# Quads of heads in fp32, gathers by index, a moved bias and pooled PSUM banks in a four-stage attention and expert kernel

**Profile.** One profiled execution on the slowest core, in us unless ns is written; L12 is line 12 of the kernel. 1 busy time (PEld: TensorE's weight loads), 2 busy tenths in 40 slices (PEclk: granted clock), 3 DMA queues, 4 the chain that ended last, 5 costly groups with the idle time before them and its releaser, 6 DMA issues.

```text
span 241.4 us, 3827 instructions
## 1 busy us (share of the span) xinstructions
PE 209.6 (87%) x1154; PEld 151.7 (63%) x1154; DVE 151.5 (63%) x464; ACT 104.5 (43%) x283; POOL 54.5 (23%) x95
## 2 busy tenths in 40 slices
PE   0785569788866989997999979999999999999995
PEld 0574467465644766575765746777785768686664
DVE  4468855568573394388958368858984755473432
ACT  2000028355113284345774537675915722483330
POOL 1370200441050000022200441205122351223332
PEclk9955555897987575899999999999999999999999
DMA  6826279012122020000011001100000000000001
GB/s 187 301 77 197 86 224 337 4 57 76 37 65 78 23 53 16 0 3 1 1 37 33 0 0 37 34 0 3 22 0 0 4 1 22 0 3 0 0 0 43
DMA packets 17139, 12.45 MB, mean 52 GB/s; under 512 B 9024, under 2 KB 16416, under 8 KB 16992
## 3 DMA queue, kind: packets, MB, share of 16 engines
q1 hardware_dynamic: 14912, 6.90, 10.0%
q10 hardware_dynamic: 2208, 5.32, 6.6%
HBM read 8.44 MB, written 0.52 MB: 37 GB/s over the span
## 4 chain that ended last, share of the span: by engine, by line
PE 50%; DVE 1%; issue 1%; ACT 0%; ACTq 0%; DVEq 0%
PE dve_bank L655 7%; PE act_bank L647 7%; PE act_bank L648 6%; PE act_bank L650 4%; PE act_bank L576 3%; PE act_bank L594 3%; PE dve_bank L640 2%; PE dve_bank L584 2%; PE dve_bank L669 2%; PE act_bank L660 2%; PE dve_bank L615 1%; PE act_bank L561 1%; PE dve_bank L660 1%; PE act_bank L449 1%; PE dve_bank L602 1%; PE act_bank L512 1%
## 5 line engine op out<-in xcount | busy, mean ns | idle before, releaser
L769 ACT ACTIVATE hx<-act_bank,we 128x256 f32<-128x256 f32 x32 | 15.2, 474 | 36.2 <-PE act_bank L650 36.1
L1065 POOL TENSOR_TENSOR ctok<-ctok,cT 128x256 f32<-128x256 f32 x28 | 20.4, 730 | 44.6 <-DVE cT L994 43.5
L913 DVE TENSOR_REDUCE mx<-dve_bank 128x2 f32<-128x512 f32 x32 | 20.7, 686 | 11.5 <-PE dve_bank L496 11.5
L725 ACT ACTIVATE pT<-act_bank 128x512 f32<-128x512 f32 x32 | 17.6, 596 | 12.1 <-PE act_bank L512 11.9
L1021 POOL TENSOR_SCALAR veps<-mv 128x2 f32<-128x2 f32 x16 | 3.1, 191 | 85.6 <-DVE mv L849 85.4
L994 DVE SCALAR_TENSOR_TENSOR cT<-dve_bank,we,hx 128x256 f32<-128x256 f32 x32 | 15.0, 481 | 10.8 <-PE dve_bank L655 10.8
L647 PE MATMUL act_bank<-xw,we 128*128 128x256 f32 x64 | 20.3, 399 | 0.0
L496 PE MATMUL dve_bank<-kstack,qstack 49*128 49x256 f32 x64 | 15.8, 382 | 4.7 <-DMA qstack<-parts 4.7
L655 PE MATMUL dve_bank<-hx,we 128*128 128x256 f32 x64 | 19.5, 404 | 0.2 <-ACT hx L770 0.2
L987 DVE TENSOR_TENSOR xw<-xnT,dve_bank 128x512 f32<-128x512 f32 x16 | 10.9, 684 | 13.3 <-PE dve_bank L640 13.3
L648 PE MATMUL act_bank<-xw,we 128*128 128x256 f32 x64 | 19.0, 379 | 0.0
(11 more groups left out here) (165 smaller groups left out, 442.1 us busy)
## 6 DMA issues: line engine op xcount, KB each, us to landing
we<-pack_e ACTq DMA_DIRECT2D x1, 1932.0 KB, 11.3
kstack<-parts SPq DMA_DIRECT2D x24, 64.0 KB, 2.6
qstack<-parts SPq DMA_DIRECT2D x24, 64.0 KB, 2.6
w2h<-head_weights SPq DMA_DIRECT2D x16, 96.0 KB, 2.4
cT<-ctx_features SPq DMA_DIRECT2D x4, 256.0 KB, 4.4
ctok<-ctx_tokens ACTq DMA_DIRECT2D x1, 1024.0 KB, 6.4
wb<-pack_b ACTq DMA_DIRECT2D x1, 594.5 KB, 6.8
xs<-x_tokens SPq DMA_DIRECT2D x4, 128.0 KB, 3.4
```

The costliest lines, as they stand in the source:

```text
L725: act.activation(pT1[:, i].rearrange("p c t -> p (c t)"), bank[:], ACT.Exp, scale=HD1 ** -0.5).then_inc(act_done, 1)
L769: act.activation(hx[:, k % EXPERT_BUFS, 0, :], bank[:, 0:T], ACT.Silu, bias=X("b1")[:, i:i + 1])
L913: dve.tensor_reduce(mx[:, b, :, i], bank[:].rearrange("p (t s) -> p t s", t=TT), AX.X, ALU.max).then_inc(dve_done, 1)
L1065: ins = pool.tensor_tensor(yT[:, b % 2, :], yT[:, b % 2, :], prod[:, k % EXPERT_BUFS, :], ALU.add)
```

**Old kernel.**

| of the kernel before | |
|---|---|
| median of 3 runs (lowest, highest) | 242.33 us (241.07, 244.44) |
| the profiled execution: its time, its span | 243.37 us, 241.4 us |
| busy PE, PEld | 209.6 us (87%), 151.7 us (63%) |
| busy DVE, ACT, POOL | 151.5, 104.5, 54.5 us |
| mean granted TensorE clock | 0.887 of full |
| s1 maxima (DVE L913), 32 | 20.7 us, mean 686 ns |
| copies of pT2 (DVE L947), 16 | 10.5 us, mean 683 ns |
| attention 2 scores (PE L576) | 14.7 us |
| depool selection matmuls (PE L615), their plan (L476) | 4.9 us, 1.7 us |
| k projection (PE L434), q projection (L454) | 5.5 us, 3.3 us |
| transposes of maxima (PE L503) | 2.2 us |
| PE's wait for qstack transfers | 4.7 us |

**Reference program.**

```python
# 1: attention over ctx: 8 heads of 16; masked keys and queries
k, v = split(src @ W_src.T + b_src) * mask;  q = (ln(x) @ W_tgt.T + b_tgt) * mask
attn = softmax(where(mask == 0, -inf, q @ k.T / sqrt(16)))
x = x + tanh(g0) * (concat([ln(x), attn @ v]) @ W_out.T + b_out)
# 2: attention over x: 4 of 16 heads (of 64), chosen per batch
idx = sort(top_k(softmax(mean(ln(x) @ Wr + br, axis=1)), 4))
x = x + tanh(g1) * (softmax(Qs @ Ks.T / sqrt(64)) @ Vs @ Wo + bo)
# 3: depool: a decaying scan over ctx rows, row chosen per token
plug = clip(cumsum(boundary_mask, axis=1) - 1, 0, plen - 1)
x = x + tanh(g2) * (depool[b, plug] + (ln(x) * g_res) @ W_in.T + b_in)
# 4: 8 experts, top 2, and a shared expert; xs = ln(x) * gate weight
h = silu(xs @ w1[e].T + b1[e]);  x2 = h @ w2[e].T + b2[e];  x3 = xs @ w3[e].T + b3[e]
y = sum over e of x2 * x3 * (idx == e);  z = silu(xt @ sw1.T) * (xt @ sw2.T) @ sw3.T
x = x + tanh(g3) * (y + z)
```

**Patch.**

- Attention 1: q and k stay fp32. The weights are padded so that each head has 32 partitions (16 features, a bias row, a maximum row); four heads fill 128 partitions, two groups hold eight. One step s1 or st is eight fp32 matmuls on four row tiles, into four banks. The negated maxima are transposed and added onto q by VectorE. The split, the stacking transfers and the constant rows are gone. k and q are two matmul groups each.
- Attention 2: two heads are scored in one step, on two row tiles; ScalarE instead of VectorE copies the transposed p2; q, k of a head are column tiles; p2, pT2, q2, k2, v2 have two buffers. The weights and biases of heads come by indirect DMA from GpSimd.
- Depool: its rows, gated and biased, are stored to DRAM and gathered by an index computed on chip; GpSimd adds them to the residual. The selection matrices and their matmuls are gone.
- Experts: b3 is added by ScalarE as it empties the bank, for all experts, and one matmul per token tile subtracts in y4 what the experts that were not chosen then contribute. The matmul with b3 is gone. Four expert buffers instead of three.
- Eight PSUM banks are pooled: the list names each step's banks. The list has a new order; the residual tensors have a place for each batch; loads are ordered anew.

```diff
+GROUPS, QUAD = 2, 4
 NH, NA, HD2 = 16, 4, 64
+HEAD_ROW = 3 * HD2 + 4
...
+BANKS = 8
+ROW_BIAS, ROW_MAX = HD1, HD1 + 1
+PT1_BUFS = 3
+EXPERT_BUFS = 4
+XW_BUFS = 2
...
+        def take(pe, step, j=0):
+            had = BANK_BEFORE[step, j]
+            if had:
+                engine, n = nth_use(*had)
+                if engine == "A":
+                    pe.wait_ge(act_done, past("act_done", had[0], n))
+                else:
+                    pe.wait_ge(dve_done, past("dve_done", had[0], n))
+            return bank_of(step, j)
...
-            def restack(step, dst, sources):
-                b = step[1]
-                sp.wait_ge(parts_done, PARTS_AT[step] + 1)
-                for r, s in enumerate(sources):
-                    for j in range(2):
-                        lo = 64 * j + HD1 * r
-                        sp.dma_start(dst[lo:lo + HD1, b % 2].bitcast(F32),
-                                     parts[64 * j:64 * j + 64, b % 2, s, :].bitcast(F32)).then_inc(stack_in[b], 16)
...
+                if what == "dp":
+                    sp.wait_ge(dve_done, past("dve_done", step))
+                    sp.dma_start(depool_rows[b].rearrange("(c p) d -> p c d", p=P), dp[:, b]
+                                 ).then_inc(dp_out[b], 16)
...
+                elif what == "s1":
+                    pe.wait_ge(dve_done, past("dve_done", ("k", b, 0)))
+                    pe.wait_ge(dve_done, past("dve_done", ("q", b, 0)))
+                    quad = [take(pe, step, r) for r in range(QUAD)]
+                    for t in range(TT):
+                        for r in range(QUAD):
+                            rows = slice(32 * r, 32 * r + 32)
+                            mm = pe.matmul(quad[r][:, t * T:(t + 1) * T], q1[rows, b % 2, i, t * P:(t + 1) * P],
+                                           k1[rows, b % 2, i, :], start=True, stop=True, tile_position=(32 * r, 0))
+                            if t == TT - 1:
+                                mm.then_inc(dve_full, 1)
+                elif what == "mt":
+                    pe.wait_ge(dve_done, past("dve_done", ("s1", b, i)))
+                    bank = take(pe, step)
+                    for t in range(TT):
+                        mm = pe.transpose(bank[:, t * P:(t + 1) * P], mxp[:, b % 2, t, i, :], ident)
+                    mm.then_inc(dve_full, 1)
+                elif what == "st":
+                    pe.wait_ge(dve_done, past("dve_done", ("mt", b, i)))
+                    quad = [take(pe, step, r) for r in range(QUAD)]
+                    for c in range(TT):
+                        for r in range(QUAD):
+                            rows = slice(32 * r, 32 * r + 32)
+                            mm = pe.matmul(quad[r][:, c * T:(c + 1) * T], k1[rows, b % 2, i, c * P:(c + 1) * P],
+                                           q1[rows, b % 2, i, :], start=True, stop=True, tile_position=(32 * r, 0))
+                            if c == TT - 1:
+                                mm.then_inc(act_full, 1)
...
-                elif what == "s1":
-                    j, pair = divmod(i, PAIRS)
-                    if i == 0:
-                        pe.wait_ge(const_rows_in, 4 * 16)
-                        pe.wait_ge(mask_rows_in[b], 2 * 16)
-                        pe.wait_ge(stack_in[b], 12 * 16)
-                    bank = take_dve(nd)
-                    lo, hi = 64 * j, 64 * j + ROW_MAX
-                    for t in range(TT):
-                        mm = pe.matmul(bank[:, t * T:(t + 1) * T], qstack[lo:hi, b % 2, pair, t * P:(t + 1) * P],
-                                       kstack[lo:hi, b % 2, pair, :], start=True, stop=True)
-                    mm.then_inc(dve_full, 1)
...
-                elif what == "st1":
-                    j, pair = divmod(i, PAIRS)
...
                 elif what == "s2":
-                    if i == 0:
-                        pe.wait_ge(act_done, ACT_AT[("qkv2", b, 0)] + 2)
-                    bank = take_act(na)
-                    lo, g = HD2 * (i % 2), i // 2
-                    for t in range(TT):
-                        mm = pe.matmul(bank[:, t * T:(t + 1) * T], q2[lo:lo + HD2, g, t * P:(t + 1) * P],
-                                       k2[lo:lo + HD2, g, :], start=True, stop=True)
-                    mm.then_inc(act_full, 1)
+                    pe.wait_ge(act_done, past("act_done", ("qk2", b, 0)))
+                    pe.wait_ge(act_done, past("act_done", ("qk2", b, 1)))
+                    pair = [take(pe, step, r) for r in range(2)]
+                    for t in range(TT):
+                        for r in range(2):
+                            rows = slice(HD2 * r, HD2 * r + HD2)
...
                 elif what == "y3":
-                    if b == 0:
...
-                    pe.wait_ge(dve_done, DVE_AT[("plan_c", b, 0)] + 1)
-                    bank = take_dve(nd)
-                    for t in range(TT):
-                        pe.matmul(bank[:, t * D:(t + 1) * D], xnT[2][:, b % 2, t * P:(t + 1) * P], w_in_g[:],
-                                  start=True, stop=False)
-                        for c in range(TT):
-                            mm = pe.matmul(bank[:, t * D:(t + 1) * D], pick[:, b % 2, c, t * P:(t + 1) * P],
-                                           dp[:, b, c, :], start=False, stop=(c == TT - 1))
+                    pe.wait_ge(w_in_done, past("w_in_done", ("wing", 0, 0)))
+                    pe.wait_ge(act_done, past("act_done", ("xt", b, 2)))
+                    bank = take(pe, step)
+                    for t in range(TT):
+                        mm = pe.matmul(bank[:, t * D:(t + 1) * D], xnT[:, 2, b, t * P:(t + 1) * P], w_in_g[:],
+                                       start=True, stop=True)
                     mm.then_inc(dve_full, 1)
...
                 elif what == "up":
-                    bank = take_act(na)
-                    pe.wait_ge(dve_done, DVE_AT[("wide", b, i // 2)] + 1)
-                    xe = xw[:, i // 2 % 2, i % 2, :]
+                    bank = take(pe, step)
+                    pe.wait_ge(dve_done, past("dve_done", ("wide", b, i // 2)))
+                    xe = xw[:, (b * E // 2 + i // 2) % XW_BUFS, i % 2, :]
                     pe.matmul(bank[:, 0:T], X("w1")[:, i * D:(i + 1) * D], xe, start=True, stop=True)
-                    pe.matmul(bank[:, T:2 * T], X("w3")[:, i * D:(i + 1) * D], xe, start=True, stop=False
-                              ).then_inc(up_read, 1)
-                    pe.matmul(bank[:, T:2 * T], b3s[:, i, :], gT[:, b, :], start=False, stop=True
+                    pe.matmul(bank[:, T:2 * T], X("w3")[:, i * D:(i + 1) * D], xe, start=True, stop=True
                               ).then_inc(act_full, 1)
...
                 elif what == "y4":
-                    bank = take_dve(nd)
-                    pe.wait_ge(dve_done, DVE_AT[("shared", b, 0)] + 1)
-                    pe.wait_ge(prod_read, E * (b + 1))
+                    bank = take(pe, step)
...
+                    pe.wait_ge(cneg_done, past("cneg_done", ("cfix_b", 0, 0)))
+                    pe.wait_ge(dve_done, past("dve_done", ("sh", b, 0)))
...
                     for t in range(TT):
                         for c in range(HALVES):
                             pe.matmul(bank[:, t * D:(t + 1) * D], gs[:, b % 2, c, t * P:(t + 1) * P],
                                       X("sw3")[:, c * D:(c + 1) * D], start=(c == 0), stop=False)
+                        pe.matmul(bank[:, t * D:(t + 1) * D], gT[:, b % 2, t * P:(t + 1) * P], cneg[:],
+                                  start=False, stop=False)
                         mm = pe.matmul(bank[:, t * D:(t + 1) * D], yT[:, b % 2, t * P:(t + 1) * P], ident,
                                        start=False, stop=True)
                     mm.then_inc(dve_full, 1)
...
+                elif what == "st":
+                    n = GROUPS * b + i
+                    if n >= PT1_BUFS:
+                        had = divmod(n - PT1_BUFS, GROUPS)
+                        act.wait_ge(act_full, past("act_full", ("pv1", *had)))
+                    for r in range(QUAD):
+                        act.wait_ge(act_full, past("act_full", step, r + 1))
+                        act.activation(pT1[:, n % PT1_BUFS, r].rearrange("p c t -> p (c t)"), bank_of(step, r)[:], ACT.Exp,
+                                       scale=HD1 ** -0.5).then_inc(act_done, 1)
...
+                elif what == "pt2":
+                    if b == 1:
...
+                    act.wait_ge(act_full, past("act_full", step))
+                    act.copy(pT2[:, b % 2, i].rearrange("p c t -> p (c t)"), bank_of(step)[:]).then_inc(act_done, 1)
+                elif what == "pv2":
...
                     act.activation(hx[:, k % EXPERT_BUFS, 0, :], bank[:, 0:T], ACT.Silu, bias=X("b1")[:, i:i + 1])
-                    act.copy(hx[:, k % EXPERT_BUFS, 1, :], bank[:, T:2 * T]).then_inc(act_done, 1)
-                elif what == "shared":
```

(116 more changed lines are left out.)

1078 lines of the change are left out of this document (543 added, 535 removed), and 4 rows, old and new, of the table USES.

**Effect.** The edit saved 21.2% of the run time.

The kernel after takes 189.84 us (189.39 to 191.67) against 243.43 us (239.62 to 247.32) of the kernel before in the same session: a ratio of 0.788, with a 95% interval of 0.7841 to 0.7919.

What follows compares the result with a forecast made beforehand. TensorE was taken as the bound, busy 209.6 of 241.4 us. About 26 us less work and 4.7 us less waiting, with part of the saving lost waiting on VectorE, gave about 28 us less: 214 us, range 204 to 227.

Steps and rivals of the forecast that it cites:

- some 26 us less work: On TensorE over the whole kernel: removed matmuls less added projections, transposes and small corrections, a net of about 26 us less.
- 4.7 us less waiting: TensorE's waits for the restacking transfers, 4.7 us, go with those transfers.
- a discount for VectorE: In the first attention, part of TensorE's saving becomes waiting for VectorE; no separate size was given.
- the other gaps would stay: TensorE's pauses other than the 4.7 us wait for restacking transfers were taken to remain.
- TensorE bounds, and that saved matmul time late counts one for one: Whole kernel: TensorE busy 209.6 of 241.4 us; late savings shorten it almost one for one, early ones only in part.
- row tiles overlap, so that a quad's step takes about 1.07 us: First attention: an s1 or st step is 16 instructions in about 1.07 us; 8 steps each make 8.6 us.
- quads: s1 and st in the first attention: 8.6 us each against 15.8 and 14.6, saving 13 us.
- depool: Selection matmuls of the depool, 4.9 us, and their plan, about 1.7 us, go.
- k, q and transposes: Added cost: padded k and q projections (first halves 5.5 and 3.3), doubled maxima transposes (2.2); with small corrections 11 to 12 us.
- The bias matmul for 12.2 us less 2: Expert stage: the w3 bias matmuls of 12.2 us go, with 2 us added for the correction.
- The counter-case, quads one behind the other: First attention: fp32 row quads run serially, s1 and st 34 us each, kernel near 257 us; chance of slower 0.03.
- VectorE would set the pace in attention 1: First attention: four maxima of 686 ns follow each quad of 1.07 us, so VectorE sets the pace there.

**Why the prediction was wrong.**

The main cause of the shorter time is the one forecast, less time on TensorE: its busy time fell by 41.3 us of the 52.3 by which the span fell. The forecast had only about half of it. About 25 us are in the groups that the change touched, about 16 in the others, for the most part because the kernel before ran them at a lower clock. The idle time of TensorE fell by another 11.0 us.

The sum of the prediction was some 26 us less work, 4.7 us less waiting, and a discount for VectorE: 28 us. The traces give 24 us more. Of these 16.5 us are groups that the sum left at their old price, 6.3 us idle time beyond the 4.7, and 2.7 us the discount; the touched groups fell about 1 us short of their 26.

- **The clock: the step that failed.** The sum priced every unchanged matmul as the trace of the kernel before had it, though its granted clock there was 0.887 on average, and 0.50 without a break from 15 to 42 us and again from 78 to 84 and from 90 to 96 us. In the kernel after the mean was 0.991 to 1.000. An estimate from the 12 us stretches of the two traces up to 120 us (TensorE's busy time times the missing share of clock): the kernel before lost about 21 us to it, the kernel after about 1. Not all of that is in the 16 us; the touched groups ran at the low clock as well. And some 3 us of the 16 are no clock at all: two groups of expert matmuls fell from 19.5 to 17.5 and from 20.3 to 19.3 us at full clock in both kernels, when the bias matmul between them went.
- **That the other gaps would stay: wrong as well, by 6.3 us.** The wait for the normalised tokens fell from 9.2 to 1.5 us, that for the stacked parts from 4.7 to 0, as forecast. How much of this belongs to the new order, to the pooled banks or to the missing transfers was not separated.
- **That TensorE bounds, and that saved matmul time late counts one for one:** right. With a matmul of the removed bias's size put back into the kernel after, it took 205.24 instead of 189.84 us, while TensorE's busy time rose by 15.4 us.
- **That row tiles overlap, so that a quad's step takes about 1.07 us:** right. It took 1.04 to 1.15 us at full clock, and s1 and st fell from 15.8 and 14.6 us to 10.3 and 9.1; the forecast was 8.6 each, and the first two steps, at a lower clock, took 3.5 us together. With the four heads of a quad on one row tile instead, the two took 94.4 us together and the kernel 265.49 and 280.46 us in two executions. With all 128 rows, one matmul behind the other at full clock, they took 59.9 us, 3.1 times the 19.4 us of the quads. The Trainium skill, in "TensorEngine Tiling (Array Packing)", section "Theoretical Speedup", gives up to four times for a dimension of at most 32. The 3.1 times of these runs agree.
- **A net of about 26 us of work:** hit by luck. Its own terms add up to 24 or 25, and the touched groups do sum to about 25, but term by term they missed both ways: quads 11.0 where it had 13, bias 7.7 where it had 10, depool 6.0 where it had 6.6, and against it 5.8 (k, q and transposes) where it had 11 to 12. The measured differences hold the change of clock as well.
- **The bias matmul for 12.2 us less 2:** mis-sized on both sides. Put back, it cost 15.4 us, with 2.2 us of it in its neighbours; the correction took 4.5 us of TensorE.
- **Why the clock was low:** partly pauses. TensorE was busy 7.5 of 12 us from 24 to 36 us at clock 0.50; extra matmuls in its early pauses raised the clock from 0.54 to 0.96 between 12 and 24 us. But also thin matmuls, those on few of the 128 rows: from 33 to 42 us TensorE had no pause, its matmuls were mostly the scores on 49 and 50 rows, and the clock was 0.50. In the kernel after, the same serial stream of score matmuls ran at a mean clock of 0.838 and 0.792 on 32 rows, and at 0.992 and 0.991 on 128 rows (224.14 and 224.34 us). In the kernel before it was 0.875 to 0.895, and with the scores on all rows 0.935 to 0.956, on the same chip. The step back from four row tiles to one is the nearest test of what the change did: it took the clock of the kernel after from 0.991 or more to those 0.838 and 0.792. That it is the filled rows by which the quads keep the clock is a reading of these runs; nothing else that four tiles change was tested by itself. The Trainium skill, in "TensorE: Matmul & The Clock Gate", section "HAM oscillation — how this bites in real kernels", explains a low clock by TensorE idling while it waits. The pause of 9.8 us that was put into the kernel after agrees with it, with a clock of 0.50 in the pause and for some 5 us behind it; the thin stream without a pause does not, and the measurement decides.
- **The counter-case, quads one behind the other:** the prediction gave 257 us for it, but its own terms (38 us more for s1 and st, 15 less for the rest) add up to about 265. The run on one row tile took 265.49 and 280.46 us, with s1 and st at 94.4 us in the longer one instead of the 68 of the prediction; with all rows in use they took 59.9 us and the kernel 224.24.
- **That VectorE would set the pace in attention 1:** it came near, 26.3 of 30 us busy from 30 to 60 us, but TensorE was busy 28.9 of them, and waited 1.3 us for maxima in all.
- **What the clock alone was worth in time is not settled; what there is speaks for much less than TensorE's 21 us.** One execution of the kernel before, unchanged, was granted the full clock: it took 235.99 us, where the median beside it was 241.45. Three others at 0.964 or 0.965 took 241.74, 242.58 and 242.84 us, no less than those near 0.90. Scores on all rows gave 6.5 us, filled pauses nothing (ratio 1.0048), and both together nothing that can be measured. In the kernel before, much of the time that the clock gave back to TensorE went into idle time: with scores on all rows it was busy 10.2 us less and idle 4.9 us more. So about 46 of the 54 us gained remain even against that one execution at full clock, against 28 forecast: by that measure a large part of what the forecast lacked is shorter waits, some of which the low clock had covered. This is argued from totals, since no profile of that execution was kept.

**What to carry to other kernels.**

Read the granted clock beside the busy time before pricing a removed piece of work: where it is low, a change that packs thin matmuls onto row tiles may shorten the unchanged ones as well. Where matmuls can't be packed, a contraction over all 128 rows may be faster than one over 32, though it computes more; here the rows were filled with other heads, and rows padded with zeros were not tried. Busy time that a higher clock saves is not yet time saved: in the kernel before about half of it turned into waits in one run, and all of it in another. And look at the clock of every execution of the same kernel: how the time follows it tells what the clock is worth, without an experiment.

**What the runs showed of the hardware.**

- A stream of fp32 matmuls on 32 rows, one behind the other, ran at clock 0.50 in stretches in which TensorE was busy 12.00 of 12 us; the same stream on 128 rows kept 1.00 from 24 to 216 us, busy 185.9 of these 192 us.
- The same kernel, with the same thin matmuls, was granted mean clocks from 0.868 to 1.000 in different executions.
- Behind a pause of 9.8 us the clock was back at its higher level at 27 us, some 5 us after matmuls had begun again, and the pause cost 9.7 us in all.
- Two fp32 matmuls on rows 0 to 63 and two on rows 64 to 127 took 1.07 us together in the kernel before, where two on one half alone took 1.06 us, although they were issued as pairs on the same half first; the interleaved order of the change was not needed for the overlap there.
- 32 fp32r matmuls of 32 rows and 256 columns kept TensorE busy for 12.2 us, 32 fp32 ones of 128 rows and 256 columns next to them (w3) for 19.0 us: in this stream they were a third cheaper, not more, and their neighbours became 2.2 us slower beside them.
